# A decoder layer on one core: feed-forward weights in slices, the first diagonal keys from two queues, the last token rows one by one

### Which function is being tuned?

```python
def reference(x, ctx_4096, ...):
    x = _layernorm(x + _L0_attn_ref(x, ...))                     # 32 heads of 16, causal
    x = _layernorm(x + _L0_xattn_ref(x, ctx_4096, ctx_4096, ...))
    x = _layernorm(x + _L0_ffn_ref(x, W_gate, W_up, W_down))

def _L0_xattn_ref(q, k, v, Wq, Wk, Wv, Wo, bo, g):               # 8 batches, 64 channels, 512 positions
    qh = softmax(Wq q, axis=-2) * SCALE
    kh = softmax(Wk k, axis=-1)
    out = (kh vh^T)^T qh
    out = Wo out + bo
    return out / max(||out||, 1e-12) * g * sqrt(DIM)

def _L0_ffn_ref(x, W_gate, W_up, W_down):
    return (silu(x W_gate^T) * (x W_up^T)) W_down^T
```

### What was edited?

In the self-attention, of the eight copies of the first tile's keys into `k_diag` five stay on the SyncE queue and three are issued by ScalarE, two after the second key evacuation and one between the evacuations of the queries. The high part of the output weight moves behind those evacuations, its low part behind the last row maxima of the first tile. In the cross-attention, the three whole loads of the feed-forward weights become 14 times three slices (128 columns of gate and up, 128 rows of down), one set behind each pair's loads from the second pair on. In the feed-forward phase, the last tile's down products of slices 12 and 13 are ordered by row, first those of the first 128 tokens; each row's residual, statistics and moments follow its own products, one square root and scale serves both, and each row is stored by itself.

```diff
--- before.py
+++ after.py
@@ -190,10 +190,10 @@
                 for low_ready in xTlow_ready:
                     sp.wait_ge(low_ready, t + 1)
 
-            def diagonal(t):
+            def diagonal(t, heads=range(HC)):
 
                 sp.wait_ge(kq_ready, 4 * t + 2)
-                for h in range(HC):
+                for h in heads:
                     sp.dma_start(k_diag[HD * h:HD * h + HD, :, h % (HC // 2), :],
                                  kT[HD * h:HD * h + HD, :, :]).then_inc(kdiag_ready, 16)
 
@@ -210,7 +210,7 @@
             load_xres(0)
             sp.dma_start(bo_all[:, :], bo_d).then_inc(bo_in, 16)
             sp.wait_ge(zeros_ready, 1)
-            diagonal(0)
+            diagonal(0, range(HC - 3))
             wait_xT(0)
             load_xT(1)
 
@@ -369,10 +369,22 @@
                 act.activation(oT_hi[:, :, :], T(p).rearrange("p (c t) -> p c t", c=DC), ACT.Copy)\
                    .then_inc(oThi_ready, 1)
 
-            for n in range(4):
-                kq(0, n, n < 2)
-                if n < 2:
-                    high_piece(6 + n)
+            def last_diagonal(heads):
+
+                for h in heads:
+                    act.dma_start(k_diag[HD * h:HD * h + HD, :, h % (HC // 2), :],
+                                  kT[HD * h:HD * h + HD, :, :]).then_inc(kdiag_ready, 16)
+
+            kq(0, 0, True)
+            high_piece(6)
+            kq(0, 1, True)
+            act.wait_ge(kq_ready, 2)
+            act.wait_ge(zeros_ready, 1)
+            last_diagonal(range(HC - 3, HC - 1))
+            kq(0, 2)
+            last_diagonal(range(HC - 1, HC))
+            kq(0, 3)
+            high_piece(7)
 
             def round_cross_operand(n):
 
@@ -434,10 +446,14 @@
             dve.wait_ge(xThi_ready, 1)
             dve.tensor_tensor(xT_lo[:, 0:DC // 2, :], xT[:, 0:DC // 2, :], xT_hi[:, 0:DC // 2, :].bitcast(F32),
                               ALU.subtract).then_inc(xTlow_ready[0], 1)
-            for i in range(len(pieces)):
+
+            def low_piece(i):
                 dve.wait_ge(w_hi_ready, i + 1)
                 dve.tensor_tensor(split_of(w_lo, i), staged(i), split_of(w_hi, i).bitcast(F32),
                                   ALU.subtract).then_inc(w_ready, 1)
+
+            for i in range(len(pieces) - 1):
+                low_piece(i)
 
             for s, n in ((t_done, 8), (masked_done, 2), (exp_done, 2), (probT_done, 2), (av_done, 2), (o_ready, 1),
                          (proj_done, 1), (y_done, 2)):
@@ -527,6 +543,8 @@
                         y_stats(t - 1, 1)
                     if u == 2:
                         normalise(t, 0)
+                if first:
+                    low_piece(len(pieces) - 1)
                 if early:
                     early_variances()
                 if last:
@@ -837,10 +855,18 @@
                 attention_sync(sp, load_first_pair)
                 load_next(0)
 
-                for w, w_d in ffn_weights:
-                    sp.dma_start(w[:, :, :], w_d).then_inc(ffn_w_in, 16)
+                def load_ffn_weights(f):
+
+                    (wg, wg_d), (wu, wu_d), (wd, wd_d) = ffn_weights
+                    for w, w_d in ((wg, wg_d), (wu, wu_d)):
+                        sp.dma_start(w[:, :, bass.ds(f * P, P)], w_d[:, :, bass.ds(f * P, P)]).then_inc(ffn_w_in, 16)
+                    sp.dma_start(wd[:, bass.ds(f, 1), :], wd_d[:, bass.ds(f, 1), :]).then_inc(ffn_w_in, 16)
+
                 with sp.Fori(1, PAIRS - 1) as i:
                     load_next(i)
+                    load_ffn_weights(i - 1)
+                for f in range(PAIRS - 2, ffn_weights[2][0].shape[1]):
+                    load_ffn_weights(f)
 
             @block.gpsimd
             def _(pool):
@@ -1429,6 +1455,7 @@
             "x2_ready", "x2_kept", "x2T_done", "x2T_hi_ready", "x2T_ready"))
         gu_done, silu_done, h_done, hhi_done, h_ready = (sem(n) for n in (
             "gu_done", "silu_done", "h_done", "h_hi_done", "h_ready"))
+        tile_done = sem("tile_done")
         down_done, y3_done, y3_stats, result_ready, stored = (sem(n) for n in (
             "down_done", "y3_done", "y3_stats", "result_ready", "stored"))
 
@@ -1440,9 +1467,12 @@
                     sp.dma_start(out_d[:, bass.ds(2 * t, 2), :], result[:, :, :]).then_inc(stored, 16)
 
                 sp.sem_inc(stored, 16)
-                with sp.Fori(0, NT) as t:
+                with sp.Fori(0, NT - 1) as t:
                     store(t)
-                sp.wait_ge(stored, 16 * NT + 16)
+                for p in range(2):
+                    sp.wait_ge(result_ready, 2 * NT - 1 + p)
+                    sp.dma_start(out_d[:, 2 * NT - 2 + p:2 * NT - 1 + p, :], result[:, p:p + 1, :]).then_inc(stored, 16)
+                sp.wait_ge(stored, 16 * NT + 32)
 
             @block.gpsimd
             def _(pool):
@@ -1652,14 +1682,27 @@
                     if not last:
                         for p in range(2):
                             low(t + 1, p)
-                    residual(t)
+                        residual(t)
+
+                def last_rows(p):
+
+                    dve.wait_ge(tile_done, p + 1)
+                    dve.wait_ge(kept, 2 * NT)
+                    dve.tensor_tensor(y3[:, p:p + 1, :], down(p).unsqueeze(1), x[:, 2 * NT - 2 + p:2 * NT - 1 + p, :],
+                                      ALU.add).then_inc(y3_done, 1)
+                    dve.wait_ge(y3_done, 2 * NT + 1 + p)
+                    dve.bn_stats(row_stats[:, p, :], y3[:, p, :]).then_inc(y3_stats, 1)
+                    dve.wait_ge(y3_stats, 2 * NT - 1 + p)
+                    ins = dve.bn_aggr(moments[:, p, :], row_stats[:, p, :])
+                    if p == 1:
+                        ins.then_inc(moments_ready, 1)
 
                 iteration(0, True, False)
                 with dve.Fori(1, NT - 1) as t:
                     iteration(t, False, False)
                 iteration(NT - 1, False, True)
-                dve.wait_ge(y3_stats, 2 * NT)
-                aggregate(NT, 0, 1)
+                for p in range(2):
+                    last_rows(p)
                 norm_terms(NT + 2)
                 finish(NT - 1)
 
@@ -1701,7 +1744,7 @@
                     if f == FC - 1:
                         ins.then_inc(down_done, 1)
 
-                pe.wait_ge(w_in, 48)
+                pe.wait_ge(w_in, 48 * FC)
 
                 def iteration(t, ahead, last):
                     pe.wait_ge(xT_ready, 2 * t + 2)
@@ -1714,14 +1757,26 @@
                     if not last:
                         for p in range(2):
                             transposes(t + 1, p)
-                    for f in range(FC - 3, FC):
-                        down_product(t, f)
+                        for f in range(FC - 3, FC):
+                            down_product(t, f)
+
+                def last_products():
+
+                    down_product(NT - 1, FC - 3)
+                    for tt in range(2):
+                        for f in range(FC - 2, FC):
+                            pe.wait_ge(h_ready, FC * (NT - 1) + f + 3)
+                            for r, part in enumerate((h_hi, h_lo)):
+                                ins = pe.matmul(down(tt), part[:, f, P * tt:P * tt + P], wd[:, f, :], start=False,
+                                                stop=(f == FC - 1 and r == 1))
+                        ins.then_inc(tile_done, 1)
 
                 iteration(0, True, False)
                 with pe.Fori(1, NT - 2) as t:
                     iteration(t, True, False)
                 iteration(NT - 2, False, False)
                 iteration(NT - 1, False, True)
+                last_products()
 
 
 def program(nc, x, xT, ctx, ctxT, wqT, wkT, wvT, woT, bq, bk, bv, bo, xwqT, xwkT, xwv, xwoT, xbo, g, wgT, wuT, wdT, out):
```

### What does the profiler show before the change?

How to read it: one execution, slowest core, us unless ns; L and a number is a source line. 1 busy time by engine, 2 the same in 40 slices (tenths; PEclk the granted TensorE clock), 3 DMA queues, 4 the chain that set the end, 5 groups by cost and what they waited for, 6 DMA issues and landing times. The chain is left out here.

```text
span 1043.6 us, 23509 instructions
## 1 busy us (share of the span) xinstructions
PE 1005.9 (96%) x8276; PEld 749.7 (72%) x8276; DVE 746.2 (72%) x1416; ACT 570.6 (55%) x1178; POOL 451.6 (43%) x428
## 2 busy tenths in 40 slices
PE   6999999999998799999999999997999999999996
PEld 5788988888876466666666666665777777777774
DVE  4564575466679699999999999997675685685633
ACT  5443433343467487777777777774344344434333
POOL 3452423242244345555445544555445444454221
PEclk9999999999999899999999999998999999999999
DMA  7322201211315422222212122200000000000001
GB/s 242 71 53 42 60 20 40 60 36 44 61 42 171 118 60 65 50 50 50 50 50 50 50 50 59 61 10 1 1 1 21 0 20 20 0 20 20 1 21 41
DMA packets 47682, 49.24 MB, mean 47 GB/s; under 512 B 21792, under 2 KB 31776, under 8 KB 47648
## 3 DMA queue, kind: packets, MB, share of 16 engines
q1 hardware_dynamic: 47648, 48.78, 17.8%
HBM read 31.99 MB, written 4.19 MB: 35 GB/s over the span
## 5 line engine op out<-in xcount | busy, mean ns | idle before, releaser
L854 POOL TENSOR_TENSOR e<-e,q_inv 128x512 f32<-128x512 f32 x128 | 130.9, 1043 | 134.7 <-DVE q_inv L1052 134.6
L1467 POOL TENSOR_TENSOR h_lo<-h,h_hi 128x256 f16<-128x256 f32 x112 | 77.3, 692 | 183.5 <-ACT h_hi L1513 182.3
L1258 PEld LDWEIGHTS ps<-ident,e 128*128 128x128 f32 x1024 | 116.3, 142 | 46.4 <-issue 23.8
L1258 PE MATMUL ps<-ident,e 128*128 128x128 f32 x1024 | 136.7, 277 | 10.7 <-ACT ekT L937 8.1
L280 POOL TENSOR_TENSOR prob<-prob,neg_max 128x512 f32<-128x512 f32 x64 | 65.4, 1043 | 180.5 <-DVE neg_max L475 180.5
L1509 ACT ACTIVATE gate<-ps 128x256 f32<-128x256 f32 x112 | 42.9, 383 | 173.7 <-PE ps L1689 173.6
L1614 DVE TENSOR_TENSOR h<-ps,gate 128x256 f32<-128x256 f32 x112 | 45.3, 404 | 102.9 <-ACT gate L1509 102.9
L1689 PE MATMUL ps<-x2T_hi,wg 128*128 128x256 f16 x448 | 105.3, 275 | 3.2 <-DVEq L1549 3.2
L1689 PE MATMUL ps<-x2T_lo,wg 128*128 128x256 f16 x448 | 105.3, 275 | 0.0
L1689 PE MATMUL ps<-x2T_lo,wu 128*128 128x256 f16 x448 | 104.6, 274 | 0.0
L1689 PE MATMUL ps<-x2T_hi,wu 128*128 128x256 f16 x448 | 104.6, 274 | 0.0
(11 more groups left out here) (201 smaller groups left out, 2485.9 us busy)
## 6 DMA issues: line engine op xcount, KB each, us to landing
c_raw<-in_ctx SPq DMA_DIRECT2D x32, 256.0 KB, 3.8
x_raw<-y SPq DMA_DIRECT2D x64, 128.0 KB, 2.3
xb<-in_x SPq DMA_DIRECT2D x8, 512.0 KB, 3.4
k_diag<-kT SPq DMA_DIRECT2D x64, 64.0 KB, 2.4
ctxT<-in_ctxT SPq DMA_DIRECT2D x32, 128.0 KB, 2.4
out<-result SPq DMA_DIRECT2D x8, 512.0 KB, 2.7
xT<-in_xT SPq DMA_DIRECT2D x7, 512.0 KB, 3.5
wg<-in_wgT SPq DMA_DIRECT2D x1, 1792.0 KB, 8.4
```

Of the source, the lines that this page charges most:

```text
L854: pool.tensor_tensor(es, es, q_inv[:, n, b, :].unsqueeze(2).broadcast_to([P, XH, HW]), ALU.mult)\
L1258: ins = pe.transpose(t_bank(b)[:, P * r:P * r + P], e[:, slot, b, P * r:P * r + P], ident[:, :])
L1467: pool.tensor_tensor(h_lo[:, f, :], h[:, f % 2, :], h_hi[:, f, :], ALU.subtract).then_inc(h_ready, 1)
```

### What were the times without the change?

| | us |
|---|---|
| median of 3 runs (1044.16 to 1046.27) | 1044.52 |
| profiled execution, its own time | 1045.48 |
| its span | 1043.6 |
| TensorE busy | 1005.9 (96%) |
| VectorE busy | 746.2 (72%) |
| ScalarE busy | 570.6 (55%) |
| GpSimd busy | 451.6 (43%) |

### Did it help?

Change in run time: -1.2%.

| | before | after |
|---|---|---|
| median, us | 1044.34 | 1032.18 |
| range, us | 1043.95 to 1046.27 | 1031.03 to 1032.48 |
| profiled execution, its own time, us | 1045.48 | 1032.26 |
| its span, us | 1043.6 | 1030.5 |

The ratio is 0.9878, 95% interval 0.9861 to 0.9895: about 12.7 us less by the ratio, 12.2 by the medians; the two profiled spans are 13.1 us apart.

A forecast was written before the change was run, and what follows sets the result against it. TensorE was taken to set the pace in all three places; 6.0 + 1.5 + 2.0 + 0.6 = 10.1 us gained, so about 1034.5 us. No range was given, only a rival at about 1047 us.

The forecast's parts named there:

- wait for the context: Second cross-attention pair: context load queued behind 5.25 MB of feed-forward weights; TensorE's 6.01 us idle taken as gone.
- half clock behind it: Second cross-attention pair: clock falls to 0.8, eight transposes ending the wait take 1.97 us; about 1.5 us more gained, an estimate.
- given back in the pair behind: After the second cross-attention pair: TensorE is busy all the time, so nothing takes the gain back.
- start: Before the first scores: eight key copies issued from two engines, issue ending about 2.3 us earlier; 2.0 us counted.
- end: Last tile: first row starts some 0.7 us earlier, products wait about 0.2, last store half as large; 0.6 us together.
- The moved low half: Low half of the output weight moves into VectorE's loop, where there is slack; costs nothing.
- The way to the other side: Cross-attention: slices' 256-byte packets delay context and token loads, 0.9 us in each of 14 pairs, about 1047 us; given little.

### Why the prediction named the right causes and too small a gain

**The main cause.** The three feed-forward weights, 5.25 MB, were issued in one queue ahead of the context load that follows them during the second cross-attention pair. ScalarE could split that context only 22.2 us after the first weight's issue, where such a load usually lands some 3.8 us after its own, and TensorE stood still for 6.01 us and then ran at half clock. The forecast spoke of the second pair's context; by the kernel's code this load fetches the third pair's. It stops the second pair because ScalarE, in its program, splits the next context (at 350.05 us) ahead of the copies of the transposed keys that TensorE waits for:

```profile
352.05 1.06 ACT L937 ACTIVATE ekT<-ps 128x512 f32<-128x512 f32 x2
```

Moving that split behind the copies might have removed the wait too; no run tried it.

With the slices alone the kernel took 1035.52 us against 1043.8 (ratio 0.9925, 7.8 us). With the weights whole, but issued behind that context load, and with the new start and end, it took 1032.17 us (ratio 0.9893, 0.9876 to 0.9909), as much as the complete change (1032.18, ratio 0.9878, 0.9861 to 0.9895) within the intervals; with the weights whole ahead of that load and the same new start and end it took 1040.99. So it is the place in the queue that cost the time, 8.8 us; the slices are one way to give it up.

**The sum was 10.1 us; the two profiled spans are 13.1 us apart, and the times give 12.2 to 12.7.** The step that failed is the size of what the wait for the context costs. The forecast took 6.0 us for it and 1.5 for the low clock behind it, 7.5 us; between the two traces it is 9.3. It is 9.4 between the traces of two other kernels that differ in the weights alone (both with the new start and end, the weights whole ahead of the load or in slices), and by the times 7.8 us with the old start and end and 8.8 with the new. Between the two traces the start and the end are larger than forecast as well, but the start's 2.8 us owes part to the execution that was traced, as told below.

| term | forecast, us | between the two traces, us |
|---|---|---|
| wait for the context | 6.0 | 7.3 |
| half clock behind it | 1.5 | 2.6 |
| given back in the pair behind | 0 | -0.6 |
| start | 2.0 | 2.8 |
| end | 0.6 | 1.0 |
| sum | 10.1 | 13.1 |

**The wait.** The forecast took TensorE's idle time, 6.01 us, for what the wait cost. But the transposes that end it came 10.09 us earlier (352.68 and 342.59 us), of which 2.81 are the lead from the start: 7.3 us. Between 334 and 338 us TensorE had run near half clock and lost 1.1 us, and that had shortened the gap by as much, for the end of the wait was set by the queue. Its granted clock is the third number from the right:

```profile
334.00:336.00 2.00, 2.00 (x34) 1.78 (x33) 1.97 (x5) 1.30 (x3) 1.84 (x3) 0.55 1.04 413
336.00:338.00 2.00, 2.00 (x10) 1.60 (x10) 1.97 (x5) 0.84 (x3) 2.00 (x1) 0.59 1.04 408
```

That the queue sets the end shows in the kernel before with throwaway matmuls put into both waits. Between the first weight's issue and the wait TensorE there had 1.6 us less of idle time and none of the 1.1 us that half clock had cost; the context came 21.7 us behind that issue, 0.5 us sooner, and the matmuls and the gap behind them took 8.5 us, 2.5 more than the 6.01. The 1.1 us is won only because the clock does not fall at that point after the change: it fell there in both traced kernels that had the weights whole ahead of the load and a gap of 1.8 us before that point, and in none of the three that had them elsewhere. Why is open.

**The clock.** The forecast saw the falling clock and sized it by eight transposes, 1.5 us. It lasted longer: from those transposes to the product of keys and context 6.77 us passed before and 4.15 after, so 2.6 us. The forecast said that nothing takes the gain back; 0.6 of the lead of 12.7 us that this makes is lost again in the next pair, perhaps because the engines behind TensorE had caught up while it stood. That reason is argued, not shown. That the idle engine is the reason was shown by filling the wait with matmuls that do nothing, in a kernel with the weights at their old place: the context came just as late (22.2 us behind the first weight's issue), the gap was 1.36 us, the granted clock behind it 1.00 and the distance 4.19 us. The Trainium skill (TensorE: Matmul & The Clock Gate, Part 1: The HAM clock gate) says that the engine's clock is gated down to half where it has been idle and is let go by activity; these traces agree, with 0.50 granted (1.2 of 2.4 GHz) behind the 6.01 us gap and 1.00 behind the filled one.

**The start.** The forecast split the issue of the eight key copies between two engines and counted 2.0 us for the wait before the first scores. Right in its mechanism: the eight took 6.08 us of issue on one queue, and now five take 3.76 us there, while ScalarE issues two in 1.88; the wait of 2.27 us is gone in this execution and 0.16, 0.64 and 0.78 us in the three other traces with the new start. The Trainium skill (DMA: Bandwidth & Descriptors, Issuing engines are not separate DMA queues) says that a second issuing engine saves the issue time alone, as the transfers share the same DMA engines; that is the saving seen here, the copies landing in 2.4 us from SyncE's queue and 2.7 from ScalarE's. What was left out of the sum are two things of opposite sign. The scores and the value projection behind the wait had run at half clock in the profiled execution, in 5.6 us (26.66 to 32.23 us) where at full clock they take 4.0 (26.24 to 30.21 us in the kernel before with matmuls in its waits): 1.6 us more. And as the scores now come earlier, the projection behind them waits 0.96 us for VectorE's values. So the 2.8 us of the table are partly luck: with the slices alone, and thus the old start, one execution had a wait of 1.63 us there and no half clock, and its second group of scores began at 30.18 us, not at 32.23. In the four traces with the new start it begins at 28.75 to 29.57 us, 0.6 to 1.4 us earlier. The start and the end together, with the weights as before, gave 2.6 us by the times (ratio 0.9975, 0.9963 to 0.9986), the 2.6 of the forecast; with 1.0 for the end that leaves 1.6 for the start, under its 2.0.

**The moved low half.** It was said to cost nothing. The lead of 2.8 us won at the start is still 2.82 us at the end of the self-attention (310.18 and 307.36 us), so that was right.

**The end.** The forecast gave 0.6 us for rows that are finished one by one. Against the feed-forward phase ahead of it, the first row's sum starts 0.7 us earlier, as forecast, and both rows' moments are done 0.4 us earlier. The rest, 0.6 us, lies between the last result and the end of the span: the store of 256 KB instead of 512 lands in 2.1 us and not in 2.7. That makes 1.0.

**The way to the other side.** The forecast's rival was that the slices' packets of 256 bytes hold up the other loads in each of 14 pairs, 0.9 us a pair; it gave that little, and rightly. The lead is 12.12 us in the third pair, 12.07 in the tenth and 11.99 in the last (716.66 and 704.67 us): 0.13 us lost over 14 pairs. The slices land in 2.6 to 2.8 us.

**Not settled.** The 7.8 us of the slices alone and the 2.6 us of start and end alone make 10.4 us, and the whole change 12.7 by its ratio; the intervals, 1.2 to 1.8 us to either side, reach over that, and the profiled execution of before was itself 1.1 us over its median. So the parts by themselves came close to their forecasts of 7.5 and 2.6 us, and by the times it is not settled how much of the shortfall each term has. Which stretches of half clock an execution has is part of that scatter, and no run here fixes it.

### What carries over to other kernels?

A bulk load that nobody needs soon belongs in the queue behind the small load that somebody needs next; changing their places was worth as much as slicing. The idle time in front of an instruction can be less than what its wait costs, here 6.01 us against 7.3 and 2.6: add what the engine lost on the way there, which the wait has hidden, and what it loses behind it while its clock is low. Read both by comparing the distance between two fixed instructions, in this stage and in one like it without the wait. And look at a second execution before a difference between two traces is put down to the change: two traces with the same start lay 2.06 us apart here.

### What did the runs show of the hardware?

Whether TensorE's clock falls behind a gap of about 2 us differs between the traced executions, one of each kernel. Behind the gap of 1.82 to 1.84 us at about 330 us it fell in the two kernels with the weights whole ahead of the context load, the kernel before among them, and not in the three with the weights sliced or behind that load; during the gap the DMA engines carried 340 to 410 GB/s in the kernel before and 225 GB/s with the whole weights behind that load, and whether the traffic has to do with it is open. Behind the gap of 2.09 us at 316 us it fell in both kernels with matmuls put into the context wait and in no other. Behind the gaps of 6.01 and 6.08 us it fell both times. One kernel's times scatter along with its clock: the kernel before took from 1041.28 to 1046.18 us in 23 executions on one chip, with a mean granted clock of 0.992 in the two fastest and 0.986 or 0.987 in the seven slowest. The Trainium skill (TensorE: Matmul & The Clock Gate, Part 1: The HAM clock gate) says that how many matmuls run slow varies from run to run of one kernel; these mean clocks, 0.986 to 0.992, agree.

The end of the wait behind the full queue followed the issue of the bulk load: 22.22, 22.23, 21.73 and 22.19 us from the first weight's issue to ScalarE's split of the context, in the four kernels with the whole weights ahead of it, whose engines came to the wait at different times.
